# A vision tower's selective scan: dt spread from float32 rows, and a sixteenth of x spread by TensorE

## What was changed

dt stays in float32: no bf16 parts are made, dt itself is stored and comes back as 4 rows, the first 12 channels of each step at partitions 0 to 3 and the other 12 at 32 to 35. Each step's spread is two float32 matmuls of 444 columns, one for each row group and PSUM bank, in place of two bf16 matmuls of 512 and 376 columns. Of the last step's x the second 12 channels are not broadcast by DMA; their 4 rows are loaded at partitions 64 to 67, PE spreads them at step 2 into bank 7, and ACT copies them into xs at step 3. The sums of all images go to bank 6, where two banks alternated. T is 37, P is 96, KI is 4, HC is 444, C4 is 4 and XR is 64.

```diff
-    bc_d = nc.dram_tensor("bc_rows", [B, ROWS, P, T], BF16).ap()
+    dt_d = nc.dram_tensor("dt_rows", [B, KI, P, T], F32).ap()
-        sel = sb("sel", [128, 2, 128], BF16)
+        sel = sb("sel", [128, 2, 128])
-        parts = sb("parts", [P, 3, KI, TOK], BF16)
+        dt = sb("dt", [P, KI, TOK])
...
-                    for m in range(KI):
-                        pool.wait_ge(s_hi, m + 1)
-                        pool.tensor_tensor(v[:, m, :], dt[:, m, :], parts[:, 0, m, :], ALU.subtract).then_inc(s_r1, 1)
...
-                    first_parts(0)
-                    for m in range(1, KI):
-                        first_parts(m)
-                        second_parts(m - 1)
-                    second_parts(KI - 1)
...
-                    for m in range(KI):
-                        dve.wait_ge(s_mid, m + 1)
-                        dve.tensor_tensor(parts[:, 2, m, :], v[:, m, :], parts[:, 1, m, :], ALU.subtract)
...
-        rows = sb3("rows_bc", [64, 2, P * T], BF16)
+        rows = sb3("rows_bc", [32 + KI, 2, C4, HC])
+        xr = sb3("x_short", [XR + KI, 2, HC])
...
         def decay_ps(n):
-            return bank(2 * (n % 3), 2)[:, 0:COLS]
+            return bank(2 * (n % 3), 2)[:, BANK - HC:BANK + HC]
...
             at = 2 * j * COLS
-            src = x_d[b, 2 * u:2 * u + 2].rearrange("m p t -> (m p t)")[at:at + 2 * COLS]
-            eng.dma_start(xs[u * NS:(u + 1) * NS, 2 * j:2 * j + 2, :].rearrange("p s f -> p (s f)"),
+            n = 2 * COLS - (HC if j == STEPS // 2 - 1 else 0)
+            src = x_d[b, 2 * u:2 * u + 2].rearrange("m p t -> (m p t)")[at:at + n]
+            eng.dma_start(xs[u * NS:(u + 1) * NS, 2 * j:2 * j + 2, :].rearrange("p s f -> p (s f)")[:, 0:n],
                           src.partition_broadcast(NS)).then_inc(s_x[j], 16)
...
-                    sp.dma_start(bc_d[b].rearrange("r p t -> p r t"),
-                                 parts[:, :, :, b * T:(b + 1) * T].rearrange("p i k t -> p (i k) t")
-                                 ).then_inc(s_wr[b % 2], 16)
+                    sp.dma_start(dt_d[b].rearrange("k p t -> p k t"), dt[:, :, b * T:(b + 1) * T]).then_inc(s_wr[b % 2], 16)
...
                 def load(b):
+                    src = dt_d[b].rearrange("k (c g f) t -> g k c (f t)", c=C4, g=2)
                     for g in range(2):
-                        sp.dma_start(rows[32 * g:32 * g + ROWS, b % 2, :],
-                                     bc_d[b].rearrange("r p t -> r (p t)")).then_inc(s_rd[b % 2], 16)
+                        sp.dma_start(rows[32 * g:32 * g + KI, b % 2, :, :], src[g]).then_inc(s_rd[b % 2], 16)
+                    from_one(sp, s_px, b - 1)
+                    sp.dma_start(xr[XR:XR + KI, b % 2, :],
+                                 x_d[b, :, P - HG2:P, :].rearrange("m p t -> m (p t)")).then_inc(s_rd[b % 2], 16)
...
-                    at = (c % (STEPS // 2)) * COLS
-                    for g, (x0, x1) in enumerate(((0, BANK), (BANK, COLS))):
-                        r = slice(32 * g, 32 * g + ROWS)
-                        mm = pe.matmul(decay_ps(n)[:, x0:x1], sel[r, c // (STEPS // 2), :],
-                                       rows[r, b % 2, at + x0:at + x1], start=True, stop=True)
+                    for g in range(2):
+                        r = slice(32 * g, 32 * g + KI)
+                        mm = pe.matmul(decay_ps(n)[:, g * HC:(g + 1) * HC], sel[r, c // C4, :],
+                                       rows[r, b % 2, c % C4, :], start=True, stop=True)
                     mm.then_inc(s_pdt, 1)
+
+                def spread_x(b):
+
+                    pe.wait_ge(s_rd[b % 2], 48 * (b // 2 + 1))
+                    from_one(pe, s_xc, b)
+                    pe.matmul(bank(7)[:, 0:HC], sel[XR:XR + KI, 1, :], xr[XR:XR + KI, b % 2, :],
+                              start=True, stop=True).then_inc(s_px, 1)
...
+                    if c == 2:
+                        spread_x(b)
...
+                def copy_x(b):
+                    act.wait_ge(s_px, b + 1)
+                    from_one(act, s_sc, STEPS * b)
+                    act.copy(xs[:, STEPS - 1, HC:COLS], bank(7)[:, 0:HC]).then_inc(s_xc, 1)
...
+                    if c == 3:
+                        copy_x(b)
...
+                    if c == STEPS - 1:
+                        pool.wait_ge(s_xc, b + 1)
```

More of the change, by code:

```diff
@@ L389, in build_scan_block @@
     STEPS = DI // 2 // GRP
-    ROWS = 3 * KI
+    HG2 = GRP // 2
+    HC = HG2 * T
+    C4 = STEPS // 2
+    XR = 64
     CG, CT = 4, 10
@@ L421, in build_scan_block @@
             l = sb2("l", [P, KI, TOK])
-            dt = sb2("dt", [P, KI, TOK])
             dtx = l
@@ L443, in build_scan_block @@
             s_xst = sem("x_stored")
-            s_hi = sem("part_hi")
-            s_r1 = sem("part_r1")
-            s_mid = sem("part_mid")
             L = dict(g["norm"], base=LN_SCAN)
@@ L470, in _ @@
                     pool.wait_ge(s_selz, 1)
[L472 to L481, removed]
+                    for half in range(2):
+                        for q in range(3):
+                            sv = sel[32 * q:32 * q + KI, :, half * NS:(half + 1) * NS]
+                            pool.affine_select(out=sv, in_=sv, compare_op=ALU.not_equal, fill=1.0,
+                                               base=-2 * half, pattern=[[-1, 2], [0, NS]],
+                                               channel_multiplier=1).then_inc(s_sel, 1)
+                    pool.wait_ge(s_sel, 6)
                     for m in range(KI):
@@ L614, in build_scan_block @@
         s_sc = sem("scanned")
+        s_px = sem("x_spread")
+        s_xc = sem("x_copied")
         s_y = sem("y_summed")
@@ L679, in spread @@
                     if c == 0:
-                        pe.wait_ge(s_rd[b % 2], 32 * (b // 2 + 1))
+                        pe.wait_ge(s_rd[b % 2], 48 * (b // 2 + 1))
                     from_one(pe, s_sc, n - 2)
-                    at = (c % (STEPS // 2)) * COLS
-                    for g, (x0, x1) in enumerate(((0, BANK), (BANK, COLS))):
-                        r = slice(32 * g, 32 * g + ROWS)
-                        mm = pe.matmul(decay_ps(n)[:, x0:x1], sel[r, c // (STEPS // 2), :],
-                                       rows[r, b % 2, at + x0:at + x1], start=True, stop=True)
-                    mm.then_inc(s_pdt, 1)
+                    for g in range(2):
+                        r = slice(32 * g, 32 * g + KI)
+                        mm = pe.matmul(decay_ps(n)[:, g * HC:(g + 1) * HC], sel[r, c // C4, :],
+                                       rows[r, b % 2, c % C4, :], start=True, stop=True)
+                    mm.then_inc(s_pdt, 1)
+                def spread_x(b):
+                    pe.wait_ge(s_rd[b % 2], 48 * (b // 2 + 1))
+                    from_one(pe, s_xc, b)
+                    pe.matmul(bank(7)[:, 0:HC], sel[XR:XR + KI, 1, :], xr[XR:XR + KI, b % 2, :],
+                              start=True, stop=True).then_inc(s_px, 1)
                 def sums(b, first, last):
@@ L693, in sums @@
                         pe.wait_ge(s_cb, 2 * (b + 1))
+                        from_one(pe, s_yd, b)
                     for i in range(first, last):
@@ L698, in sums @@
                                 at = q * TILES + 32 * i
-                                mm = pe.matmul(bank(6 + b % 2)[32 * q:32 * q + 32, 0:DI // 2],
+                                mm = pe.matmul(bank(6)[32 * q:32 * q + 32, 0:DI // 2],
                                                c_diag[:, b % 2, at:at + 32], hs[:, b % 2, :, t, :],
@@ L708, in turn_y @@
                     for c in range(2):
-                        mm = pe.transpose(bank(6 + b % 2)[0:P, 256 + c * 128:256 + (c + 1) * 128],
+                        mm = pe.transpose(bank(6)[0:P, 256 + c * 128:256 + (c + 1) * 128],
                                           y_tok[:, b % 2, c * P:(c + 1) * P], ident[:, :])
@@ L754, in copy_y @@
                     act.copy(y_tok[:, b % 2, :].rearrange("p (c f) -> p f c", c=STEPS),
-                             bank(6 + b % 2)[:, 0:DI // 2].rearrange("p (f c) -> p f c", c=STEPS)).then_inc(s_yc, 1)
+                             bank(6)[:, 0:DI // 2].rearrange("p (f c) -> p f c", c=STEPS)).then_inc(s_yc, 1)
+                def copy_x(b):
+                    act.wait_ge(s_px, b + 1)
+                    from_one(act, s_sc, STEPS * b)
+                    act.copy(xs[:, STEPS - 1, HC:COLS], bank(7)[:, 0:HC]).then_inc(s_xc, 1)
                 copy_b(0)
@@ L797, in take_y @@
                         o = yT[:, 2 * u:2 * u + 2, b * T:b * T + TP].rearrange("p c (q i) -> p c q i", i=CT)
-                        y = bank(6 + b % 2)[0:P, 256:512].rearrange("p (c q x) -> p c q x", c=2, q=CG)
+                        y = bank(6)[0:P, 256:512].rearrange("p (c q x) -> p c q x", c=2, q=CG)
                         add = dve.tensor_tensor(o, y[:, :, :, u * CT:(u + 1) * CT], o, ALU.add)
```

## What the kernel has to compute

```python
xp, z = jnp.split(x @ W_in, 2, axis=-1)
Bm, Cm = jnp.split(xp @ W_x, 2, axis=-1)
dt = jax.nn.softplus(xp @ W_dt + b_dt)
A = -jnp.exp(A_log)
def step(h, inp):
    x_t, dt_t, B_t, C_t = inp
    dA = jnp.exp(dt_t[..., None] * A)
    h = dA * h + (dt_t * x_t)[..., None] * B_t[:, None, :]
    return (h, jnp.einsum('bdn,bn->bd', h, C_t))
y = (selective_scan(xp, dt, A, Bm, Cm) + xp * D) * jax.nn.silu(z)
return y @ W_out
```

## Where the time went without the edit

| what | value |
|---|---|
| three runs | 825.41, 830.86, 834.67 us; median 830.86 us |
| the profiled execution | 821.32 us, span 819.4 us |
| L808 DVE scans | 128, 248.8 us busy, 1,992 ns each |
| L785 POOL products | 128, 242.2 us busy, 1,919 ns each |
| L762 ACT decays | 128, 122.3 us busy, 956 ns each |
| L685 PE spreads | 256 matmuls, 68.2 us busy |
| DMA issues, scan | x_rows to xs: 128 of 444.0 KB; bc_rows to rows_bc: 32 of 83.2 KB; parts to bc_rows: 16 of 83.2 KB |
| DMA packets | 60,468 in all, 35,448 of them under 512 B |

### One profiled run, no edit

How to read it: one execution, slowest core, us unless ns; L and a number is a source line. 1 busy time by engine, 2 the same in 40 slices (tenths; PEclk the granted TensorE clock), 3 DMA queues, 4 the chain that set the end, 5 groups by cost and what they waited for, 6 DMA issues and landing times. The chain is left out here.

```text
span 819.4 us, 12039 instructions
## 1 busy us (share of the span) xinstructions
PE 600.3 (73%) x4691; PEld 426.2 (52%) x4691; DVE 502.8 (61%) x616; ACT 329.2 (40%) x475; POOL 423.5 (52%) x313
## 2 busy tenths in 40 slices
PE   2869803667555655765746899999997887769997
PEld 2536500222222221222435799999984665469996
DVE  5235827889998999999447765334112565365532
ACT  1221444445555455545164314443301335354450
POOL 0021427888989999999264505555405011036441
PEclk9959955555656677567867669999985999759997
DMA  4040379999999999998071012220002000032200
GB/s 119 1 92 0 41 132 190 218 223 221 222 235 233 236 239 246 237 231 194 0 205 37 1 54 82 85 80 0 1 1 30 0 2 2 24 99 68 72 12 22
DMA packets 60468, 85.77 MB, mean 105 GB/s; under 512 B 35448, under 2 KB 49316, under 8 KB 60420
## 3 DMA queue, kind: packets, MB, share of 16 engines
q1 hardware_dynamic: 59344, 84.43, 45.1%
q10 hardware_dynamic: 1076, 0.68, 0.3%
HBM read 82.36 MB, written 2.73 MB: 104 GB/s over the span
## 5 line engine op out<-in xcount | busy, mean ns | idle before, releaser
L808 DVE TENSOR_TENSOR_SCAN hs<-PS,xs 128x888 f32<-128x888 f32 x128 | 248.8, 1992 | 39.8 <-POOL xs L785 23.3
L785 POOL TENSOR_TENSOR xs<-xs,bb 128x888 f32<-128x888 f32 x128 | 242.2, 1919 | 42.8 <-DMA xs<-x_rows 42.7
L762 ACT ACTIVATE PS<-PS,a_neg 128x864 f32<-128x864 f32 x128 | 122.3, 956 | 139.8 <-PE PS L685 139.4
L1280 POOL TENSOR_TENSOR moe_hid_lo<-moe_hid,moe_hid_hi 128x592 fp32r<-128x592 f32 x72 | 109.3, 1544 | 122.0 <-ACT moe_hid_hi L1452 121.4
L685 PE MATMUL PS<-rows_bc,sel 12*128 12x512 bf16 (+1 forms) x256 | 68.2, 489 | 127.5 <-DVE hs L808 101.5
L685 PEld LDWEIGHTS PS<-rows_bc,sel 12*128 12x128 bf16 x256 | 13.2, 97 | 186.3 <-DVE hs L808 131.9
L1325 PE MATMUL PS<-moe_x_hi,moe_w_hi 128*128 128x296 f32 x288 | 89.9, 322 | 19.9 <-DVE moe_x_lo L1493 14.2
L1342 PE MATMUL PS<-moe_w_hi,moe_hid_hi 128*128 128x192 f32 (+1 forms) x360 | 101.4, 282 | 0.9 <-DVE moe_gT L1567 0.9
L1458 ACT ACTIVATE moe_hid<-PS,VB 128x592 f32<-128x592 f32 x72 | 54.3, 756 | 117.6 <-PE PS L1325 108.9
L1342 PE MATMUL PS<-moe_w_lo,moe_hid_hi 128*128 128x192 f32 (+1 forms) x360 | 101.3, 281 | 0.0
L1342 PE MATMUL PS<-moe_w_hi,moe_hid_lo 128*128 128x192 f32 (+1 forms) x360 | 101.1, 281 | 0.0
(11 more groups left out here) (242 smaller groups left out, 805.8 us busy)
## 6 DMA issues: line engine op xcount, KB each, us to landing
xs<-x_rows SPq DMA_DIRECT2D x128, 444.0 KB, 9.1
moe_w<-in_L_ffn_w SPq DMA_DIRECT2D x8, 576.0 KB, 5.6
moe_w<-in_L_ffn_w SPq DMA_DIRECT2D x8, 384.0 KB, 3.2
moe_w<-in_L_ffn_w SPq DMA_DIRECT2D x16, 192.0 KB, 4.1
rows_bc<-bc_rows SPq DMA_DIRECT2D x32, 83.2 KB
moe_w<-in_L_ffn_W SPq DMA_DIRECT2D x8, 288.0 KB, 3.0
img<-in_x SPq DMA_DIRECT2D x3, 576.0 KB, 6.8
moe_w<-in_L_ffn_W SPq DMA_DIRECT2D x8, 192.0 KB, 2.4
```

The lines of the kernel that those rows point to most:

```text
L762: act.activation(d, d, ACT.Exp, scale=a_neg[:, 0:1]).then_inc(s_da, 1)
L785: pool.tensor_tensor(x, x, bb[:, b % 2, :].unsqueeze(1).to_broadcast([128, GRP, T]), ALU.mult).then_inc(s_u, 1)
L808: dve.tensor_tensor_scan(hs[:, b % 2, :, :, c].rearrange("p f t -> p (f t)"), decay_ps(n), xs[:, c, :], 0.0, ALU.mult, ALU.add).then_inc(s ...
L1280: pool.tensor_tensor(hid_p[s][1][:, m, :], hid[(s * MC + m) % 3][:, :], hid_p[s][0][:, m, :].bitcast(F32), ALU.subtract).then_inc(s_hlo, 1)
```

## Expected

The prediction took VectorE's scan to set the pace (128 scans of 1,992 ns, 255 us), lacking x because the DMA engines are full. Its terms, -3 -2 -12 +3 = -14 us, gave 817 us, range 798 to 842.

## Timing with the edit

Change in run time: +6.8%.

| | median | runs | ratio, 95% interval |
|---|---|---|---|
| before | 828.23 us | 825.41 to 834.67 us | |
| after | 884.26 us | 883.43 to 888.80 us | 1.0676 [1.0597, 1.0755] |

The profiled execution took 884.17 us, its span 882.1 us. The scans ran from 120.55 to 396.19 us before (275.6 us) and from 122.14 to 459.53 us after (337.4 us): 61.8 us of the 62.7 us between the two spans lie there. VectorE's scans hardly changed (1,998 ns each where they took 1,992).

The account below looks back on a forecast made before the run.

Parts of the forecast that it names:

- PE is busier, so its clock should mostly be the high one. I charge 3 us.: PE in the scan: mostly the high clock, though an image's first two steps may hold the scan up; 3 us lost.
- The size of a step: Each step's float32 spread on PE: four instructions, 1.5 us at the low clock if the two row groups overlap.
- the high clock's 0.8 us: Each step's float32 spread on PE at the high clock, if the two row groups overlap: 0.8 us.
- The rival that was named: PE in the scan: row groups run one after the other, 18.2 us an image, about 860 us; slower by over 1%, 0.22.
- about 16.1 us now: The rival's figure for PE's image before the change, set against 18.2 us after it.
- The gain in x: DMA in the scan: some 9% fewer bytes of x and rows, 12 of VectorE's 23.3 us of waiting back.
- The start: Ahead of the scan: 3 us from dropping bf16 casts and subtractions, 2 us from loading a third of the bytes.
- the wait for the stores of x: Ahead of the scan: the block also waits for these stores, so removing casts and subtractions was counted at only 3 us.

## Afterwards

### Why the prediction was wrong

**The main cause.** The float32 spreads of dt ran at TensorE's low clock (granted 0.50) throughout the scan and made TensorE set the pace there: an image took 21.47 us where VectorE's eight scans need 16. With the float32 spreads of dt alone, and nothing of x through TensorE, the kernel took 889.15 us against 826.77 us. With the whole change but dt rounded to one bf16 part it took 798.34 us against 829.06 us, at a mean granted clock of 0.57 over the scan. With the float32 spreads of dt alone, but each of them stretched from 4 to 64 rows by rows that meet zeros and the two groups at partitions 0 and 64, the clock rose to 0.88 over the scan and the kernel took 819.28 us against 829.06 us. So it takes both, float32 columns and the low clock; either taken away removes the loss.

**The step that failed** was "PE is busier, so its clock should mostly be the high one. I charge 3 us." TensorE was busier, 19.86 of 20 us by the profile, and its granted clock stayed at 0.50 from the first image to the last. Charged at 3 us, this term was about 62 us (889.15 - 826.77, with the change of dt alone and what that saves ahead of the scan included). The trace of before gave a warning: its clock was 0.62 over the scan, and in the images around 300 us it rose during the sums (24 of them in 1.83 us, where the low clock takes 2.15) and fell again in the steps behind them (a spread back from 0.39 to 0.58 us), where only spreads from 12 rows ran and TensorE stood idle for 0.7 to 1.6 us before each:

```profile
300.82 1.83 PE L699 MATMUL PS<-hs,c_diag 128*32 128x192 f32 x24
...
307.81 0.39 PE L685 MATMUL PS<-rows_bc,sel 12*128 12x512 bf16 x2 [1.16 <-DVE hs L808]
...
309.79 0.58 PE L685 MATMUL PS<-rows_bc,sel 12*128 12x512 bf16 x2 [1.60 <-DVE hs L808]
```

The change put 1.78 us of 4-row spreads between two rounds of sums, where the bf16 pair took about 0.5 us, and in the whole scan the clock was not seen to rise, not even in the sums. Why 4-row spreads leave it low, the runs do not show; they show that it rose with 64 rows.

The Trainium skill, "TensorE: Matmul & The Clock Gate", section "What's actually happening", says that "the default state is throttled, and activity releases the throttle", and that the gate goes by how busy TensorE has been. The trace agrees on the first half: ahead of the scan, with TensorE idle from 110.0 to 118.9 us, the kernel before had 0.50. On the second, the busy time of the profile alone did not tell the clock here: TensorE stayed at 0.50 while 99% busy with 4-row spreads and sums, and stood at 0.76 to 1.00 in stretches of 20 us, at 0.90 or more in most of them, while 75 to 84% busy with 64-row spreads and the same sums.

**The size of a step was right, its place in the sum was not.** The prediction worked out 1.5 us for a step's spread at the low clock, if the two row groups overlap (3 us if not). The decays of the last steps of an image followed each other every 1.48 us, so they did overlap; with sums behind it a spread took 1.78 us. But the sum of the forecast went by the high clock's 0.8 us. The prediction's numbers, with the 1.50 us that the two shorter rounds of sums took at the low clock before, give 8 x 1.5 + 2.15 + 2.15 + 1.50 + 1.50 = 19.3 us of TensorE an image, already over VectorE's 16; that was not worked out. At the low clock four steps with sums cost 3.85, 3.85, 3.22 and 3.22 us of TensorE against 2 us of VectorE, and with three buffers of decays the other steps gave back only a part: VectorE waited 5.4 us an image (1.11, 1.86, 1.20 and 1.21). In all, its waits for decays came to 105.2 us, 25.5 us of them ahead of the first scan, where it had been idle 15.9 us before.

**The rival that was named** (the two groups run one after the other, 860 us) came within 25 us of the time, by luck: it assumed the high clock, which never came, and the groups overlap, even three of them. Its "about 16.1 us now" is an image with hardly a wait; over the whole scan an image took 17.2 us before (275.6 / 16), and from there the same working comes to about 840 us.

**The gain in x** was forecast at 12 us, with dt's fewer bytes counted in, and was about right as a size: with the x part alone the kernel took 813.5 us against 826.77 us (0.9863 [0.9788, 0.9938]), and VectorE's wait for GpSimd fell from 23.3 to 10.1 us, of which 4.9 us went to new waits for decays. In the whole change it could not show: with TensorE setting the pace the DMA engines were busy 0.74 of the time instead of 1.03 (images around 300 us), and x was no longer what the scan lacked.

**The start** was forecast to gain 5 us and lost 1.6 us: the first scan began at 122.14 instead of 120.55 us. Silu did leave the path, ending at 97.38 instead of 107.50 us, but the wait for the stores of x, which the prediction had seen and counted too little for, held the block until 109.2 us. Before, the last of these stores had landed at 107.3 us, only 0.2 us ahead of the end of silu, so it stood next in line. From the first load of rows to the first spread it took 7.5 us instead of 7.2, with a third of the bytes, though there the spread also waited for the new load of x's short rows; with the change of dt alone, without that load, it took 7.0 us (110.93 to 117.96). So the bytes of the rows were 0.2 us of that time, not 2.

### What to carry to other kernels

Before a small matmul is moved from bf16 to float32, price it at the low clock and add it to what else TensorE does in the same step; a fuller TensorE is no promise of the high clock, so read the granted clock beside the busy share. If a float32 spread is wanted, filling it up to 64 rows with rows that meet zeros, the groups at partitions 0 and 64, cost no column here and brought the clock up. Judge the two halves of a change by themselves: here one gained 13 us and the other lost 62 us.

### What the runs showed of the hardware that was not expected

- 4-row float32 matmuls kept TensorE 99% busy by the profile for over 300 us at a granted clock of 0.50. With 64 rows a group, at partitions 0 and 64, the clock was 0.88 over the scan; with 32 rows at 0 and 32 it rose only in the tenth image, in one run, and then in some images and not in others; why is open.
- Float32 matmuls in two row groups overlap, 1.48 us for the four instructions of a step (444 columns, low clock), and a third group beside them added nothing: 21.47 us an image with it and 21.46 us without.
- The stores of x_rows, four of 222 KB in packets of 148 bytes, held the block until 109.2 us though the last was issued at 96.54 us; it took 12.3 us to land. What made it slower than before, where the last was issued some 4 us later and landed in 6.8 us, was not tried.
